# Conv portions, seam fillers and copies on ScalarE in a four-layer vision kernel on eight cores

## The edit

Layer 0: nine matmuls on a tile of ones ahead of the first load, two and five fillers (`keep_busy`: matmuls whose result is not used) elsewhere, one exponential three units later. Layer 1: five fillers at the end. Perceptrons: five result banks in rotation, and ScalarE writes three of the second half's high parts. Layer 2: six conv portions of 8, 5, 5, 5, 5 and 4 quads, so that turning and projecting the conv come one unit earlier, and half of the mixed projections stands in the last unit.

```diff
 norm_mlp
-        up = [banks[:, i, 0:size] for i in (4, 5, 6, 0)]
+        up = [banks[:, i, 0:size] for i in (4, 5, 6, 0, 3)]
@@ tensor
-                    if n:
-                        pe.wait_ge(gelu_done, (n - 1) * MT + m + 1)
-                    three_products(pe, up[m], ...)
+                    at = n * MT + m
+                    if at >= len(up):
+                        pe.wait_ge(gelu_done, at - len(up) + 1)
+                    three_products(pe, up[at % len(up)], ...)
@@ scalar
-                for n in range(2):
-                    for m in range(MT):
-                        gelu(n, m)
+                for m in range(MT):
+                    gelu(0, m)
+                for m in range(MT):
+                    gelu(1, m)
+                    if m < MT - 1:
+                        act.wait_ge(gelu_done, MT + m + 1)
+                        act.activation(hs[0][:, 1, m, :], hid[:, 1, m, :], ACT.Copy).then_inc(hid_high_act, 1)
@@ vector, hidden(n, m)
-                    dve.wait_ge(gelu_done, n * MT + m + 1)
-                    dve.tensor_copy(hs[0][:, n, m, :], hid[:, n, m, :]).then_inc(hid_high, 1)
-                    dve.wait_ge(hid_high, n * MT + m + 1)
+                    if n == 0 or m == MT - 1:
+                        dve.wait_ge(gelu_done, n * MT + m + 1)
+                        dve.tensor_copy(hs[0][:, n, m, :], hid[:, n, m, :]).then_inc(hid_high, 1)
+                        dve.wait_ge(hid_high, MT + 1 if n else m + 1)
+                    else:
+                        dve.wait_ge(hid_high_act, m + 1)
                     dve.tensor_tensor(hs[1][:, n, m, :], hid[:, n, m, :], hs[0][:, n, m, :], ALU.subtract)...
 conv_layer
+        idle = ph.sb("idle", [P, TILE])
@@ tensor
+                pe.wait_ge(idle_ready, 1)
+                for _ in range(9):
+                    pe.matmul(banks[:, 7, 0:TILE], idle[:, :], idle[:, :], start=True, stop=True)
                 pe.wait_ge(loads.first, 16)
                 norm1.on_pe(pe, lambda n: (loads.x[n * PART // CH], 16))
+                keep_busy(pe, banks[:, 3, 0:2 * P], cst[:, 0:2 * P], 2)
                 pe.wait_ge(diag_built, len(pe_taps))
...
                 for n in range(2, PARTS):
                     norm2.spreads(pe, n)
+                keep_busy(pe, banks[:, 3, 0:2 * P], cst[:, 0:2 * P], 5)
                 offsets(range(NT // 2, NT))
@@ scalar
-                others = {HU + 1: lambda: located.exponentials(act, 1)}
+                others = {HU + 4: lambda: located.exponentials(act, 1)}
@@ vector
+                dve.memset(idle[:, :], 1.0).then_inc(idle_ready, 1)
                 dve.wait_ge(loads.first, 16)
 global_layer, tensor
                 values(NG - 1, 1)
+                keep_busy(pe, flip[:, 1].rearrange("p k t -> p (k t)"), idle_w, 5)
 window_attention
-    DONE = (0, 5, 10, 14, 19, 23, 28, 32)
+    DONE = (0, 8, 13, 18, 23, 28, 32)
@@ tensor
                     elif u == len(DONE) - 1:
                         project_conv()
+                    else:
+                        project_mixed(range(0, NW // 2))
                     values(u)
-                project_mixed(range(0, NW // 2))
                 pe.wait_ge(added, NW // 2)
@@ scalar
-                    if u == 2:
+                    if u == 1:
                         keep_conv(0)
```

More of the change, by code:

```diff
@@ L376, in norm_mlp @@
         hs = [ph.sb(f"hid_{part}", [P, 2, MT, size], F32R) for part in ("high", "low")]
-        up = [banks[:, i, 0:size] for i in (4, 5, 6, 0)]
+        up = [banks[:, i, 0:size] for i in (4, 5, 6, 0, 3)]
         down = [banks[:, i, 0:size] for i in (7, 1)]
-        names = ("x_high", "x_low", "up_ready", "gelu_done", "hid_high", "hid_low", "down_ready", "added")
-        x_high, x_low, up_ready, gelu_done, hid_high, hid_low, down_ready, added = (ph.sem(s) for s in names)
+        names = ("x_high", "x_low", "up_ready", "gelu_done", "hid_high", "hid_high_act", "hid_low", "down_ready", "added")
+        x_high, x_low, up_ready, gelu_done, hid_high, hid_high_act, hid_low, down_ready, added = (ph.sem(s) for s in names)
         with nc.Block() as block:
@@ L405, in rise @@
                 def rise(n, m):
-                    if n:
-                        pe.wait_ge(gelu_done, (n - 1) * MT + m + 1)
-                    three_products(pe, up[m], [w[:, m * P:(m + 1) * P] for w in w1], [v[:, n, :] for v in xs], True, True).then_inc(up_ready, 1)
+                    at = n * MT + m
+                    if at >= len(up):
+                        pe.wait_ge(gelu_done, at - len(up) + 1)
+                    three_products(pe, up[at % len(up)], [w[:, m * P:(m + 1) * P] for w in w1], [v[:, n, :] for v in xs], True, True).then_inc(up_ready, 1)
                 def fall(n, m):
@@ L440, in gelu @@
                     act.wait_ge(up_ready, n * MT + m + 1)
-                    act.activation(hid[:, n, m, :], up[m], ACT.Gelu, bias=column(vecs, b1, m)).then_inc(gelu_done, 1)
+                    act.activation(hid[:, n, m, :], up[(n * MT + m) % len(up)], ACT.Gelu, bias=column(vecs, b1, m)).then_inc(gelu_done, 1)
                 ph.table(act, ACT.Sqrt, const(cst, "ident", 0, 1))
@@ L638, in conv_layer @@
         names = ("cleared", "diag_built", "begun", "tap_done", "conv_ready", "dw_done", "staged", "projected_ready", "biased", "edges", "base_ready", "bias_ready",
-                 "om_ready", "om_read", "opening_dx", "opening_abs", "opening_hx")
+                 "om_ready", "om_read", "opening_dx", "opening_abs", "opening_hx", "idle_ready")
         (cleared, diag_built, begun, tap_done, conv_ready, dw_done, staged, projected_ready, biased, edges, base_ready, bias_ready,
-         om_ready, om_read, opening_dx, opening_abs, opening_hx) = (ph.sem(s) for s in names)
+         om_ready, om_read, opening_dx, opening_abs, opening_hx, idle_ready) = (ph.sem(s) for s in names)
         def rows_of(t, at, count):
```

## What the kernel has to compute

```python
# layer 0: depthwise 3x3 conv of the normalized x gives features for offsets and mask
x1 = gelu(ln(dwconv(ln(x)))); offset = x1 @ off_w + off_b; m = softmax(x1 @ mask_w + mask_b)
xh = xh + dcnv3_core(xproj, offset, m) @ out_w + out_b
xh = xh + gelu(ln(xh) @ mlp_w1 + mlp_b1) @ mlp_w2 + mlp_b2
# layer 1: attention over all 1024 positions
x = gamma * attention(x) + x
# layer 2: 8x8 windows, 8 heads, and a depthwise 9x9 conv of the values
out = softmax(q @ k.T + bias) @ v
gz  = depthwise_conv9x9(v) + gaze_b
xf  = shortcut + (out + gz) @ proj_w.T + proj_b
xf  = xf + gelu(ln(xf) @ fc1_w.T + fc1_b) @ fc2_w.T + fc2_b
# layer 3: attention over patch embeddings, then a perceptron of the same form
```

## Where the time went without the edit

| | us |
|---|---|
| median of 3 runs (lowest, highest) | 630.46 (628.01, 630.75) |
| the profiled execution: its time, its slowest core's span | 628.97, 627.4 |
| TensorE busy matmuls | 568.4 (91%) |
| VectorE, ScalarE, GpSimd busy | 466.7, 365.6, 363.5 |
| 0 to 48 us (opening of layer 0): TensorE busy | 41.1 |
| 48 to 424 us (the 144 units): TensorE busy | 370.06 |
| 479 to 545 us (layer 2): TensorE busy | 47.5 |

### One profiled run, no edit

How to read it: one execution, slowest core, us unless ns; L and a number is a source line. 1 busy time by engine, 2 the same in 40 slices (tenths; PEclk the granted TensorE clock), 3 DMA queues, 4 the chain that set the end, 5 groups by cost and what they waited for, 6 DMA issues and landing times. The chain is left out here.

```text
span 627.4 us, 15517 instructions; the slowest of 8 cores (619.0 to 627.4 us)
## 1 busy us (share of the span) xinstructions
PE 568.4 (91%) x5667; PEld 510.9 (81%) x5667; DVE 466.7 (74%) x660; ACT 365.6 (58%) x507; POOL 363.5 (58%) x224
## 2 busy tenths in 40 slices
PE   6969989999999999999999999988998676888886
PEld 5548989999999999999999999965787455566565
DVE  1677989999899999888888887856671585163645
ACT  3777686578667557656755774453764533353244
POOL 1039979999999999999999998210101321002010
PEclk9979989999999999999999999999998989999999
DMA  8100000000000000000000000074000000081000
GB/s 240 39 1 1 2 2 1 2 2 2 2 2 2 1 2 2 2 1 2 3 1 2 3 2 1 2 245 157 1 2 18 2 4 5 1 266 72 2 2 17
DMA packets 2521, 17.44 MB, mean 28 GB/s; under 512 B 784, under 2 KB 1168, under 8 KB 1936
## 3 DMA queue, kind: packets, MB, share of 16 engines
q1 hardware_dynamic: 2448, 16.45, 8.0%
HBM read 16.19 MB, written 0.26 MB: 26 GB/s over the span
## 5 line engine op out<-in xcount | busy, mean ns | idle before, releaser
L776 PE MATMUL l_banks<-l_vs,l_wgt_t 128*128 128x88 f32 x2304 | 346.7, 260 | 0.4
L776 PEld LDWEIGHTS l_banks<-l_vs,l_wgt_t 128*128 128x128 f32 x2304 | 345.0, 192 | 1.3 <-issue 1.1
L936 POOL TENSOR_TENSOR l_wgt<-l_hx,l_hy 128x1024 f32<-128x1024 f32 x144 | 313.6, 2199 | 20.7 <-PE l_banks L758 16.1
L758 PE MATMUL l_banks<-cst,l_wgt 128*128 128x128 f32 x1152 | 312.5, 273 | 2.7 <-ACT l_wgt_t L866 2.7
L866 ACT ACTIVATE l_wgt_t<-l_banks 128x1024 f32<-128x1024 f32 x144 | 147.4, 1024 | 114.7 <-PE l_banks L776 112.2
L758 PEld LDWEIGHTS l_banks<-cst,l_wgt 128*128 128x128 f32 x1152 | 203.3, 177 | 3.5 <-issue 3.5
L1036 DVE TENSOR_TENSOR l_picked<-l_banks,l_pick 128x704 f32<-128x704 f32 x144 | 127.2, 883 | 33.2 <-PE l_banks L776 32.1
L1042 DVE TENSOR_REDUCE l_core<-l_picked 128x8 f32<-128x792 f32 x128 | 123.4, 965 | 0.0
L1004 DVE TENSOR_TENSOR l_hx<-l_om,cst 128x1152 f32<-128x1152 f32 (+1 forms) x32 | 48.5, 1519 | 0.0
L848 ACT ACTIVATE l_hx<-l_hx 128x1152 f32<-128x1152 f32 (+1 forms) x32 | 36.7, 1147 | 4.0 <-DVE l_hx L1004 3.6
L853 ACT ACTIVATE l_hx<-l_hx 128x1152 f32<-128x1152 f32 (+1 forms) x32 | 36.6, 1144 | 0.2
(11 more groups left out here) (411 smaller groups left out, 788.7 us busy)
## 6 DMA issues: line engine op xcount, KB each, us to landing
bands<-in_bands SPq DMA_DIRECT2D x1, 6144.0 KB, 21.9
conv<-in_conv SPq DMA_DIRECT2D x1, 4096.0 KB, 19.5
late<-in_late SPq DMA_DIRECT2D x1, 2496.0 KB, 13.6
conv<-in_conv SPq DMA_DIRECT2D x1, 1024.0 KB, 6.4
x<-in_x SPq DMA_DIRECT2D x2, 256.0 KB, 4.2
cst<-in_cst SPq DMA_DIRECT2D x1, 374.5 KB, 8.4
early<-in_early SPq DMA_DIRECT2D x1, 344.0 KB, 5.7
rows<-in_rows SPq DMA_DIRECT2D x1, 344.0 KB, 6.4
```

The costliest lines, as they stand in the source:

```text
L758: last = pe.transpose(flip[n % 2][:, p, :], wgt[:, n % 3, p].rearrange("t r x -> t (r x)"), const(cst, "ident"))
L776: last = pe.matmul(val[n % 2][:, p, 0:SC], wgt_t[:, n % 2, p, :], vs[:, g].rearrange("p c k -> p (c k)"), start=True, stop=True)
L936: pool.tensor_tensor(wgt[:, n % 3], hx[:, i % 2, u * UP:(u + 1) * UP, :].unsqueeze(2).broadcast_to([P, UP, STRIP, W]), hy[:, i % 2, u * UP ...
```

## Forecast, written ahead of the run

TensorE was taken to bound the kernel nearly throughout, with the change acting on its edges through waits and a lowered clock. Terms: 5 + 1 + 2.5 + 2 = 10.5 us off 630.5, so 620.0 us, between 613.5 and 627.5.

## Measured

The edit saved 1.4% of the run time.

The changed kernel takes 621.42 us (median) against 629.95 us for the kernel before: a ratio of 0.986, 95% interval 0.9818 to 0.9902, or 8.5 us off. In some executions cores of one half of the chip, or of both, run most of the program at a lower granted clock and the time is 10 to 30 us longer (here one of four, 643.34 us); the ratios leave them out, the medians count them. The profiled execution took 620.26 us, its slowest core 618.4 us.

What follows compares the result with a forecast made beforehand.

Steps and rivals of the forecast that it cites:

- the opening and its fillers: Layer 0: warming matmuls bring the higher clock forward, 4 us; five fillers ahead of the last offsets, 1 us more.
- the fillers that end the global layer: End of the global layer, ahead of the window layer: the five fillers there give about 1 us.
- the perceptrons: Three perceptrons: ScalarE's three high copies relieve VectorE, whose low parts held TensorE 1.1 and 1.0 us in two; 2.5 us.
- the window layer: Layer 2: conv projection a unit earlier moves its end up some 3 us, larger first portion takes back 1; 2 us.
- variances and spreads: First normalization, at the lower clock: with the higher clock brought forward they lose about 1.5 us each.
- the convolution: First convolution in the opening, eight matmuls in 5.57 us: it loses 1.6 us if the higher clock comes forward.
- The last offsets: Opening: the five fillers ahead of them meet the stretch at granted clock 0.50, 1 us.
- its tail: End of the window layer: with two mixed projections in the conv projection's place, last keep and square move up some 3 us.
- the larger first portion: Window layer's conv: the eight-quad first portion takes back 1 us of the 3 us gained at the layer's end.
- the fifth bank: Perceptrons, second half: the fifth result bank gives little, because that half waits for its inputs.

## Looking back

### Why the prediction was right in its total and wrong in two of its terms

The kernel went from 629.95 to 621.42 us; 620.0 was forecast, as 5 us from the opening and its fillers (matmuls whose result is not used), 1 from the fillers that end the global layer, 2.5 from the perceptrons and 2 from the window layer. That the total came so close is luck: a term that was missed nearly paid for one that did not arrive.

- **Opening, 5 us: right in mechanism, 4.1 measured.** The fillers bring the higher clock forward: up to the second norm 23.85 us became 21.75, from there to the first evacuation 25.1 became 23.1. With the opening's fillers alone taken out the two stretches went back to 23.25 and 25.15 us. The first stretch varies: three more kernels with the same opening took 20.0 to 21.1 us, so the whole gain is 4.1 to 5.8 us by execution. The parts were mis-sized. The forecast had 4 us up to the second norm, 1.5 each for variances and spreads and 1.6 for the convolution, read from the slowest core. On the median core the variances lost 1.65 us, the spreads 0.6 (TensorE waited 2.4 us on the slowest core for ScalarE's first squares, and the higher clock was lost again), and the convolution nothing, as it was slow on only three of eight cores before. The last offsets gained 2.0 us where 1 was forecast.
- **What the opening gave, the window layer took: the main failure.** The forecast gave the window layer 2 us, 3 from its tail less 1 for the larger first portion of the conv, on top of the 1 us of the fillers before it. The tail, from the last flips to the next norm, gave 3.3 us (6.42 became 3.12). The first two stretches of the layer gave 1.0 us (26.2 became 25.2), as forecast: over the layer's first 12 us the granted clock had been below 1.00 on four of eight cores, and was 1.00 on all after. But the first portion took back 2.9 us (1.40 became 4.29), and the units 1.5 (28.75 became 30.29), which now hold the 2.0 us projection of the conv. The step that failed is the price of the larger portion, put at 1 us. The prediction gave no working for it; TensorE's own time for the 72 more matmul records would be 0.7 us, as 192 took 1.82. The runs showed that the stretch is paced by the arrival of TensorE's instructions, in 16 KB blocks some 4 us apart, and that its length depends on where a block ends. The opening's sixteen fillers, over 400 us earlier, moved that place by 64 records: TensorE then stopped for 2.14 us (core 0) inside the first portion. Without the fillers the window layer took 59.95 us, not 63.7; with sixteen tiny matmuls in their place, 64.25 us; with the fillers and 48 tiny ones more, 60.5 us. So by these profiles the fillers gain 3.6 us in the opening and lose 3.7 in the window layer: the kernel without them takes 620.36 us.
- **Where the quads stand did not matter while instructions were the limit.** With the 32 quads of conv channels dealt as 5, 5, 6, 6, 6 and 4 in place of 8, 5, 5, 5, 5 and 4, and the rest unchanged, the first portion fell to 1.15 us, the units grew to 34.1, and the layer took 63.6. With the whole change of the window layer put back it took 63.9 us: the units took 30.2 us without the conv's projection, where the same portions had taken 28.75 before.
- **The missing term: 2.1 us from the exponential.** The forecast did not count moving one ScalarE exponential by three units. At its old place ScalarE waited 2.7 us for VectorE and TensorE 2.3 us for ScalarE, and the granted clock then fell to 0.50 for a stretch on seven of eight cores. With it put back the units took 354.75 us, not 352.35, and the kernel 623.71 us. The rows were in the profile before.
- **Perceptrons, 2.5 us: 3.05 measured, the mechanism shown for about half.** The stretches that hold them fell by 0.9, 0.85 and 1.3 us. TensorE's waits for low parts fell from 1.1, 1.1 and 1.0 us to 0.6, 0.6 and 0.4, 1.6 us together; what gave the rest is open, and the first stretch also holds the global layer and its fillers. As forecast the fifth bank gives little: a wait of 1.0 us for the second half's inputs remains in each. No run put the perceptrons back alone, so this rests on the two traces.

The main cause of the 8.5 us, then: as the kernel stands, the opening's clock (4.1 us), the perceptrons (3.05) and the exponential (2.1 from before to after; 2.4 when it alone was put back) less 0.9 lost in the window layer. Read against the kernel without the opening's fillers, nearly the same total comes from the perceptrons, the exponential and a window layer 2.9 us shorter. What the change of the window layer is worth alone at a favourable block end was not tried, nor how much of the 1.0 us at the layer's start comes from the fillers of the global layer.

### What to carry to other kernels

Where TensorE runs many small matmuls, look for idle time put down to "issue" and for the spacing of the instruction transfers. In the window layer the stretch was as long as its instructions took to arrive, and moving quads within it gained nothing; fewer, wider instructions are the thing to try, which no run here did. In such a stretch a few instructions added anywhere earlier can move the stops, so judge a filler or a reordering over every stretch of the trace, not only where it acts. Before sizing a term, read it on all cores: the slow convolution of the slowest core was that of three cores in eight. And before moving TensorE's work, read which in-order engine stands between it and its buffers: one ScalarE exponential placed three units later was worth over 2 us.

### What the runs showed of the hardware that was not expected

TensorE can outrun its own instruction stream. In the conv's first portion 174 matmul records and their weight loads took 1.67 us, while blocks of 16 KB came some 4 us apart; the stop that followed was 2.14 us, and the next stop came 254 records later. Adding 192 records to the fillers' 64 brought the stop back to the same record as with neither, so the places repeat with a block of 256 records; 16 KB over 256 gives an estimate of 64 bytes for each. The Trainium skill, "Runtime: NRT & Kernel Launch", section "Instruction fetch mechanics", states that the instruction memory is refilled in 16 KiB blocks of 256 instructions, fetched ahead by the sequencer; the trace agrees with the size (0.13 MB in 8 packets, and 254 records from stop to stop). It also says of a block's boundary that its cost is "mostly hidden"; here the stops stand open in the trace, and the measurement decides. Why a block takes some 4 us is open.
